# Moving the scaling of the cross-attention probabilities from GpSimd to VectorE

**Trace summary.** One profiled execution on the slowest core, in us unless ns is written; L12 is line 12 of the kernel. 1 busy time (PEld: TensorE's weight loads), 2 busy tenths in 40 slices (PEclk: granted clock), 3 DMA queues, 4 the chain that ended last, 5 costly groups with the idle time before them and its releaser, 6 DMA issues. The chain is left out here.

```text
span 1202.2 us, 17021 instructions
## 1 busy us (share of the span) xinstructions
PE 957.6 (80%) x4852; PEld 607.8 (51%) x4853; DVE 576.7 (48%) x1409; ACT 431.1 (36%) x980; POOL 544.3 (45%) x703
## 2 busy tenths in 40 slices
PE   2465887879579987769999993898983599999994
PEld 1222433334247765547666661566662266666662
DVE  5344545555367757742222223999975322222221
ACT  2114555546235446635444451222220222222221
POOL 0414445433244540235864435666621556655652
PEclk9758999999899987859999997999997699999998
DMA  4326233330100004014444444433315222322233
GB/s 158 99 73 217 52 81 81 80 100 10 39 5 23 18 18 152 19 31 134 130 131 131 131 122 153 130 113 96 95 40 225 97 41 45 48 48 47 45 40 92
DMA packets 61224, 101.84 MB, mean 85 GB/s; under 512 B 12176, under 2 KB 50000, under 8 KB 60496
## 3 DMA queue, kind: packets, MB, share of 16 engines
q1 hardware_dynamic: 45152, 71.23, 18.4%
q0 software_dynamic: 15872, 29.54, 12.2%
q10 hardware_dynamic: 144, 0.38, 0.1%
HBM read 70.44 MB, written 32.57 MB: 86 GB/s over the span
## 5 line engine op out<-in xcount | busy, mean ns | idle before, releaser
L1962 DVE COPY el_hT<-el_h 128x128 f32<-128x128 f32 (+1 forms) x136 | 55.7, 409 | 310.5 <-PE el_h L1910 310.5
L1781 POOL DMA_INDIRECT el_xg<-rows_l,FROM x120 | 115.8, 965 | 101.7 <-PE el_x L1892 83.7
L1879 PE MATMUL el_gu<-gate_up_sb_l,el_xT 128*128 x320 | 146.9, 602 | 1.8 <-ACT el_xT L1934 1.8
L1928 ACT ACTIVATE el_sil<-el_gu 128x128 f32<-128x128 f32 (+1 forms) x136 | 50.5, 371 | 229.6 <-PE el_gu L1879 229.6
L580 ACT ACTIVATE sa_pT<-sa_ps_unit 128x512 f32<-128x512 f32 (+1 forms) x176 | 92.0, 559 | 109.7 <-PE sa_ps_unit L463 109.4
L1879 PE MATMUL el_gu<-shared_weights,el_xT 128*128 x384 | 110.9, 412 | 11.0 <-issue 7.3
L331 POOL TENSOR_SCALAR_AFFINE_SELECT sa_pT<-sa_pT 128x256 f32<-128x256 f32 (+1 forms) x96 | 45.5, 482 | 133.9 <-ACT sa_pT L580 133.9
L638 DVE CUSTOM_DVE_ANT_0 sa_masked<-sa_ps_s,sa_mask 128x384 bf16<-128x384 f32 (+1 forms) x128 | 75.0, 620 | 40.1 <-PE sa_ps_s L448 40.0
L463 PE MATMUL sa_ps_unit<-sa_stack 99*128 99x512 bf16 (+3 forms) x256 | 64.8, 310 | 36.8 <-DMA sa_stack<-sa_mrow 36.6
L1879 PEld LDWEIGHTS el_gu<-shared_weights,el_xT 128*128 128x128 f32 x384 | 66.5, 193 | 49.1 <-issue 43.7
L1879 PEld LDWEIGHTS el_gu<-gate_up_sb_l,el_xT 128*128 128x128 f32 x320 | 58.6, 193 | 61.7 <-issue 61.7
(11 more groups left out here) (239 smaller groups left out, 1894.4 us busy)
## 6 DMA issues: line engine op xcount, KB each, us to landing
sorted_y_l<-el_yg SPq DMA_DIRECT2D x96, 128.0 KB, 2.5
split_keys<-sa_parts SPq DMA_DIRECT2D x16, 384.0 KB, 2.5
sa_stack<-split_keys SPq DMA_DIRECT2D x32, 192.0 KB
shared_weights<-gate_up_l SPq DMA_DIRECT2D x1, 4352.0 KB, 14.1
sa_stack<-split_keys SPq DMA_DIRECT2D x32, 128.0 KB
rows_l<-x_xn SPq DMA_DIRECT2D x32, 128.0 KB, 1.7
shared_weights<-down_l SPq DMA_DIRECT2D x8, 512.0 KB, 3.7
down_sb_l<-down_l SPq DMA_DIRECT2D x1, 2176.0 KB, 8.7
```

Source lines behind the costliest of these rows:

```text
L1781: nc.gpsimd.indirect_dma_start(xg[:, t % R, :], None, g.rows[m.name], bass.IndirectOffsetOnAxis(ap=g.FROM[:, t - first:t - first + 1], axi ...
L1879: last = nc.tensor.matmul(gu_ps[r % 2][:, n:n + w], xT[:, r % 2, c, :], gate_up[:, e_mid, c, n:n + w], start=c == 0, stop=c == CC - 1)
L1962: nc.vector.tensor_copy(hT[:, r % 2, :, :].rearrange("p c n -> p (c n)"), h_ps[:, :I]).then_inc(s_he, 1)
```

**Old kernel.**

| | before |
|---|---|
| median of 3 runs | 1204.43 us (1202.48 to 1204.67) |
| the profiled execution's own time | 1203.95 us |
| its span | 1202.2 us |
| PE / DVE / ACT / POOL busy over the span | 957.6 / 576.7 / 431.1 / 544.3 us |
| PE / DVE / POOL busy from 385.4 to 413.0 us (four turns) | 26.02 / 21.46 / 14.86 us of 27.60 |

**Task.**

```python
qc = _heads(x @ Wcq + bcq)
kc = _heads(cross_input @ Wck + bck)
vc = _heads(cross_input @ Wcv + bcv)
attc = jnp.einsum('bhqd,bhkd->bhqk', qc, kc) * scale
y = y + jnp.einsum('bhqk,bhkd->bhqd', jax.nn.softmax(attc, axis=-1), vc)
y = y.transpose(0, 2, 1, 3).reshape(x.shape[0], T, C)
return y @ Wp + bp
```

**Patch.** The multiplication of the probabilities moves to the vector engine. GpSimd's turn no longer has it; VectorE's turn has it last, right behind the sum and the reciprocal, with a wait for the reciprocal. The same helper now also serves the layer-1 cross-attention, where VectorE already did this multiplication with the same instruction.

```diff
 def softmax_scale(nc, ex, rden, s_nrm, k):
-    nc.gpsimd.tensor_tensor(ex[:, k, :, :], ex[:, k, :, :], rden[:, k, :].unsqueeze(2).broadcast_to([P, H, S]), ALU.mult)\
+    nc.vector.tensor_tensor(ex[:, k, :, :], ex[:, k, :, :], rden[:, k, :].unsqueeze(2).broadcast_to([P, H, S]), ALU.mult)\
         .then_inc(s_nrm, 1)
...
             @block.gpsimd
...
                     if wp:
                         t, r, _ = wp
                         norm.pool(pool, t, r % 2)
-                    if new:
-                        t, r, _ = new
-                        pool.wait_ge(s_rd, t + 1)
-                        softmax_scale(nc, ex, rden, s_nrm, r % 2)
                 skewed(pool, NT, D, U, turn)
...
             @block.vector
...
                         dve.wait_ge(s_ex, t + 1)
                         softmax_sum(nc, dve, ex, den, rden, s_den, s_rd, t, r % 2)
+                        dve.wait_ge(s_rd, t + 1)
+                        softmax_scale(nc, ex, rden, s_nrm, r % 2)
                 skewed(dve, NT, D, U, turn)
```

More of the change, by code:

```diff
@@ L1380, in turn @@
                         dve.wait_ge(s_rd, t + 1)
-                        nc.vector.tensor_tensor(ex[:, r % 2, :, :], ex[:, r % 2, :, :],
-                                                rden[:, r % 2, :].unsqueeze(2).broadcast_to([P, H, S]), ALU.mult).then_inc(s_nrm, 1)
+                        softmax_scale(nc, ex, rden, s_nrm, r % 2)
                     if lg:
```

**Estimate beforehand.** Two nearly equal chains, one through TensorE and one VectorE's fixed order, bound each turn, with VectorE setting the pace after the change. 12 x 0.75 + 0.2 = 9.2 us on 1204.4 gave 1213.6, predicted as 1213.5 us, range 1210.5 to 1216.5.

**Outcome.** New time over old: 1.0037, so close to no change.

| | before | after |
|---|---|---|
| median of 8 runs each | 1203.65 us | 1208.2 us (1206.5 to 1210.97) |
| ratio, 95% interval | | 1.0037 (1.0026 to 1.0048) |
| span of the profiled execution | 1202.2 us | 1206.5 us |
| PE / DVE / ACT / POOL busy over the span | 957.6 / 576.7 / 431.1 / 544.3 us | 965.3 / 593.4 / 431.9 / 515.2 us |

The kernel is slower, by 4.6 us; 1213.5 us was forecast. The stage with the change can be cut at four marks in the trace: VectorE's first, fourth and last (16th) maximum, and the table load of ScalarE with which the next stage begins.

A forecast was written before the change was run, and what follows sets the result against it.

The forecast's parts named there:

- 1.25 us more into VectorE's order against 0.5 us of room: Middle turns of the changed stage: the multiplication uses up VectorE's room ahead of the maximum, lengthening each by about 0.75 us.
- GpSimd's relief takes away a wait of TensorE of 0.4 us a turn: Middle turns: GpSimd copies y earlier, ending TensorE's 0.4 us wait, but TensorE then waits longer for VectorE.
- the rival: Handover from GpSimd's scaling to its y copy and TensorE sets the pace; up to 4.8 us back, 1199.6 us; faster: 0.03.
- the first tiles lose about 0.2 us: Start of the stage: maxima wait 2.74 and 1.05 us, so the first tiles lose about nothing and 0.2 us.
- The drain of the pipeline is about even: End of the stage, where the last tiles run out: about no change in time.

**Why the prediction was right in direction and wrong in size.**

The main cause of the slowdown is as forecast: VectorE works through a fixed order, the multiplication stands in it ahead of the next tile's maximum, and there was room for less than half of it. The twelve full turns of the stage (from the fourth tile's maximum to the 16th's) went from 82.27 to 89.31 us, 7.04 us more. With no multiplication on either engine they took 82.26 us and with half of it on VectorE 83.18 us; with the multiplication on VectorE and a like one on GpSimd as well they took 89.33 us; with two multiplications on VectorE 104.94 us. GpSimd's load makes no difference to a turn, VectorE's makes all of it.

Point by point:

- The forecast put 1.25 us more into VectorE's order against 0.5 us of room, so 0.75 us a turn. The room was right (0.52 us), the added time was mis-sized, and over the twelve turns this is the larger of the two big misses. It is 1.12 us, since the reciprocal now hands over to the multiplication after 0.29 us, where the residual used to start 0.31 us behind it, and the residual starts 0.09 us before the multiplication's recorded end. The turn grew by 0.59 us; over 12 turns the forecast was 9.0 us and 7.04 us came, 2.0 us too much.
- The forecast said that GpSimd's relief takes away a wait of TensorE of 0.4 us a turn, but no time, and that TensorE would wait longer for VectorE instead. The first is right, and with it the rival is out by which GpSimd's multiplication set the pace: when GpSimd copied y (the tensor to which TensorE adds the sum over values) ahead of its scaling in the old kernel, a turn stayed at 6.85 us and the wait of 0.4 us moved to ScalarE's output. In the changed kernel TensorE's largest wait is for that output too, 0.45 us a turn; ScalarE in turn waits for VectorE's shift.
- The forecast said that the first tiles lose about 0.2 us. The fill, from the first to the fourth maximum, was 0.48 us shorter. From the first to the second maximum it took 7.10 us instead of 7.86: the second score product took 2.92 us instead of 3.68, since the granted clock fell to 0.50 a little later in that profile (it was 0.78 over 334 to 336 us, against 0.59). Six executions of other kernels took 7.41 to 7.81 us there, so this is not shown to come from the change and is best called luck. The other two steps of the fill lost 0.28 us, near the forecast.
- "The drain of the pipeline is about even": this step failed in its mechanism. The drain, from the 16th maximum to the next stage, is 1.82 us shorter. Before, GpSimd's last scaling stood ahead of its copy of y, TensorE idled 1.72 us for it with nothing else to do, and its granted clock fell from 1.00 to 0.50 for the transposes and projection behind. Changing only that order in the old kernel shortened the drain from 23.14 to 19.23 us, with the clock at 1.00 in that stretch. Loading GpSimd again in the changed kernel brought the pause for y back, now of 2.76 us and with the clock at 0.50 behind it, and the drain grew from 21.32 to 23.82 us. The change took the same pause away, but got less than half of those 3.9 us. TensorE had another pause of 1.27 us, behind which the clock fell too, and VectorE's last multiplication delays the end by itself: with half of it, at a clock of 1.00, the drain was 0.83 us longer than with none. How the rest divides between the two is not shown.

Together: 2.0 us less in the turns, 0.7 us less in the fill and 1.8 us less in the drain are the 4.5 us by which 9.2 us forecast exceed the 4.7 us measured in the stage. The range was too narrow because it allowed for the turn alone and held the two ends, a third of the stage's time, as known.

On the clock the Trainium skill has the same from its side: "TensorE: Matmul & The Clock Gate", section "What's actually happening", has a gate that halves the array's clock to 1.2 GHz according to how busy TensorE has been. This case's rows agree with that: the pause of 1.72 us was followed by 0.50, and the kernels without scaling, with half of it or with y copied first, whose pauses were 0.75 us at most until the last transposes were through, kept 1.00 so far. They also show that one pause is not the whole condition: later in the drain of each of these kernels, and of the kernels before and after the change, a pause of about 1.3 us left the clock at 1.00, while the one of 1.27 us in the changed kernel was followed by 0.50.

What is not settled: leaving the scaling out, or copying y earlier, made the whole kernel about 6 us faster, and the stage 5.3 and 4.6 us. Behind the stage the profiles show another 2.2 and 2.7 us less, of which 1.0 and 1.4 us lie in the next stage, where the granted clock was back at 1.00 earlier. But ahead of the stage, where nothing differs, these executions lie 0.9 us below and 1.7 us above the one before, so a single profile does not give such a part to a microsecond. Moving VectorE's multiplication a turn later was to hide it in idle time; it held up TensorE's transposes instead (8.26 us a turn), so it tested a placement and not the room.

**What to carry to other kernels.**

Before moving work to another engine, measure how early that engine reaches its next wait behind the place where the work goes in, a wait that does not itself hang on the engine's own earlier work of the turn: up to that the work is nearly free (half the multiplication cost 0.07 us a turn), past it each instruction costs its full length. The engine's whole idle time is not that room. VectorE idled 1.5 us a turn in the kernel before (27.60 us less 21.46 us busy, over four turns), but 0.7 us of it were its wait for ScalarE's exponential, which stayed at 0.72 us under the load, and only the 0.52 us ahead of the maximum took up the multiplication. Then cost the ends of the pipeline apart from the turn: with few tiles they are a third of the stage, and a wait that is hidden in the middle stands bare there. The cheaper mend of this stage was on the engine that the work was taken from: letting GpSimd copy y ahead of its scaling gave a ratio of 0.9949.

**What the runs showed of the hardware.**

A pause of 1.72 us of TensorE in the drain cost 3.9 us, measured by copying y ahead of the scaling, which removes it: the granted clock had fallen to 0.50 behind it, where the eight transposes took 1.97 us and not the 1.04 us of the middle of the stage.

VectorE's multiplication of 128x1024 is recorded with 1.23 us, but the residual, which does not depend on it, started 1.14 us after it (394.06 - 392.92 in the changed kernel): in a row of such instructions the recorded times add up to too much.

A GpSimd multiplication of 128x1024 took 1.90 us while VectorE was at other work and 2.94 us when VectorE's multiplication of 1.22 us had started 0.04 us ahead of it, while VectorE's own kept its 1.22 us. The Trainium skill has a rule for this: "SBUF — State Buffer", section "SBUF: two separate sides", says that a VectorE operation with two SBUF inputs and a GpSimd operation that reads SBUF take one pair of ports in turn, the later one standing still for the whole of the other. The 1.04 us more is near the 1.18 us that VectorE's still had to run, so the trace agrees. The stand-in also read other tensors than the scaling did, and no run here has it without VectorE's multiplication beside it, so the cause is not isolated.
